# A selective-scan kernel: Softplus on ScalarE, a third decay buffer, a sixth state buffer

**Profile.** How to read it: one execution, slowest core, us unless ns; L and a number is a source line. 1 busy time by engine, 2 the same in 40 slices (tenths; PEclk the granted TensorE clock), 3 DMA queues, 4 the chain that set the end, 5 groups by cost and what they waited for, 6 DMA issues and landing times.

```text
span 1054.5 us, 17608 instructions; the slowest of 8 cores (1041.9 to 1054.5 us)
## 1 busy us (share of the span) xinstructions
PE 857.6 (81%) x6236; PEld 715.7 (68%) x6236; DVE 944.3 (90%) x957; ACT 944.4 (90%) x1801; POOL 738.3 (70%) x444
## 2 busy tenths in 40 slices
PE   3789888882588878988898888888878988897897
PEld 3678778781476757776676667676757776676775
DVE  3999999998888998899899889988998899898987
ACT  1988999899499999999999799999989999998984
POOL 0003000000699997999899879989997999899996
PEclk8977989896699999999999999999999999999999
DMA  8987989991013114212311321122113112111311
GB/s 250 336 259 255 293 276 307 337 298 30 21 40 82 41 40 102 71 41 68 105 41 41 91 82 41 49 83 81 41 50 109 54 42 88 45 41 40 100 52 60
DMA packets 40685, 118.16 MB, mean 112 GB/s; under 512 B 5043, under 2 KB 5043, under 8 KB 33430
## 3 DMA queue, kind: packets, MB, share of 16 engines
q1 hardware_dynamic: 40598, 117.04, 35.6%
HBM read 108.37 MB, written 8.65 MB: 111 GB/s over the span
## 4 chain that ended last, share of the span: by engine, by line
PE 26%; ACT 22%; POOL 18%; DVE 17%; issue 11%; DMA 3%; SPq 2%; DVEq 0%; POOLq 0%; ACTq 0%
POOL h L476 13%; PE BP L1125 10%; ACT bT L554 7%; ACT avals L560 6%; PE Y L1085 6%; DVE bT L865 5%; DVE h L919 5%; PE M L998 2%; ACT h L585 2%; PE Y L1103 2%; DMA duT<-in_L_attn_u 2%; DVE soft L782 2%; DVE xt L817 2%; POOL work L452 2%; POOL xq L458 2%
## 5 line engine op out<-in xcount | busy, mean ns | idle before, releaser
L476 POOL TENSOR_TENSOR h<-h,crep 128x1024 f32<-128x1024 f32 x256 | 604.3, 2373 | 36.5 <-DVE h L919 26.0
L1125 PE MATMUL BP<-ident,bT 128*128 128x128 f32 x2048 | 327.6, 284 | 101.0 <-DVE h L919 49.0
L554 ACT ACTIVATE bT<-duT,BT 128x512 f32<-128x512 f32 x512 | 362.9, 710 | 43.8 <-PE BP L1125 42.9
L1125 PEld LDWEIGHTS BP<-ident,bT 128*128 128x128 f32 x2048 | 230.6, 142 | 199.0 <-DVE h L919 103.2
L560 ACT ACTIVATE avals<-delta,Aneg 128x512 f32<-128x512 f32 x512 | 362.3, 709 | 0.1
L919 DVE TENSOR_TENSOR_SCAN h<-avals,state,BP 128x512 f32<-128x512 f32 x256 | 314.1, 1267 | 31.5 <-PE BP L1125 12.7
L919 DVE TENSOR_TENSOR_SCAN h<-avals,BP 128x512 f32<-128x512 f32 x256 | 302.6, 1210 | 40.2 <-ACT avals L560 23.0
L1085 PE MATMUL Y<-ident,h 128*128 128x128 f32 x2048 | 307.6, 274 | 6.4 <-POOL h L476 6.4
L1085 PEld LDWEIGHTS Y<-ident,h 128*128 128x128 f32 x2048 | 240.7, 141 | 7.8 <-POOL h L476 7.8
L474 POOL COPY state<-h 128x2 f32<-128x2 f32 x128 | 26.3, 206 | 123.2 <-DVE h L919 123.0
L446 POOL TENSOR_TENSOR delta<-soft,work 128x1024 f32<-128x1024 f32 x16 | 37.8, 2364 | 69.2 <-DVE work L791 69.2
(11 more groups left out here) (166 smaller groups left out, 1019.6 us busy)
## 6 DMA issues: line engine op xcount, KB each, us to landing
crep<-c_rows SPq DMA_DIRECT2D x128, 256.0 KB, 3.3
h<-in_L_attn_u SPq DMA_DIRECT2D x30, 1024.0 KB, 7.6
avals<-in_L_attn_u SPq DMA_DIRECT2D x22, 1024.0 KB, 8.7
duT<-in_L_attn_u SPq DMA_DIRECT2D x10, 1024.0 KB, 8.3
xt<-in_L_attn_u SPq DMA_DIRECT2D x8, 1024.0 KB, 7.1
out<-xt SPq DMA_DIRECT2D x8, 1024.0 KB, 6.0
work<-in_L_ffn_weight SPq DMA_DIRECT2D x1, 1024.0 KB
c_rows<-dbl SPq DMA_DIRECT2D x8, 32.0 KB, 6.9
```

What stands on the lines that cost most here:

```text
L476: g.tensor_tensor(hn, hn, crep[:, step % NCREP].unsqueeze(1).to_broadcast([P, NC // 2, L]), ALU.mult).then_inc(prod_done, 1)
L554: ins = a.activation(bT[:, s % 2, i], duT[:, q, i], ACT.Copy, scale=BT[:, q, i, n:n + 1])
L1125: last = t.transpose(BP[unit % NBP][:, j * P:(j + 1) * P], bT[:, buffer, j, c * P:(c + 1) * P], ident[:, :])
```

**Starting point.**

- time, median of 3 (lowest to highest): 1052.92 us (1048.76 to 1060.18)
- the profiled execution's own time: 1056.32 us
- span of its slowest core (others from 1041.9): 1054.5 us
- busy over the span: PE / DVE / ACT / POOL: 857.6 / 944.3 / 944.4 / 738.3 us
- 100 to 200 us: DVE / ACT / DMA share: 96.29 us / 94.59 us / 0.92
- the same piece of the chain of waits two chunks apart (L919): 584.09 and 781.47 us
- last scan ends, last instruction on Y's path starts: 1043.97 us, 1046.50 us

**Task.**

```python
xn = _layernorm(x)                                   # x: (32, 1024, 512)
x_dbl = xn @ W_x.T                                   # 64 + 16 + 16 columns
delta_r, Bm, Cm = split(x_dbl)
delta = softplus(delta_r @ W_dt.T + b_dt)
A = -exp(log_A)                                      # (512, 16)
h[t] = exp(delta[t] * A) * h[t-1] + delta[t] * Bm[t] * xn[t]     # 16 states a channel
y = sum over the states of h[t] * Cm[t], + xn * D_param
ffn = fake_quant_fp8(xn) @ fake_quant_fp8(weight).T + bias       # one scale for the whole tensor
return x + y + ffn
```

**Patch.** Delta is made by ScalarE's Softplus out of PSUM, four instructions a chunk; Abs, Exp, Ln, Identity, VectorE's `add_log` and `lose_one` and GpSimd's `add_delta` are gone. Softplus has a table set of its own, loaded ahead of soft0 and changed back behind soft3, and no decay is made between; 12 are made in slots 16 to 21, two in each, for slots 16 to 27. The memory of `soft` and half of `work` becomes a third buffer of decays and a sixth of h; LAG is 4. The input's landing ring has 7 places. Setup buffers move.

```diff
-LAG = 3
-NH = 5
+LAG = 4
+NH = 6
+NA = 3
+NB = 2
-LANDINGS = 6
+LANDINGS = 7
-XN_LOAD_AT = 7
-STORE_AT = 4
+XN_LOAD_AT = 8
+STORE_AT = 5
-... "pre0": 17, "pre1": 21, "pre2": 25, "pre3": 29,
+... "pre0": 17, "pre1": 18, "pre2": 22, "pre3": 23,
-          "abs0": 18, "exp0": 19, "log0": 20, "whole0": 22, "abs1": 22, "exp1": 23, "log1": 24,
-          "whole1": 26, "abs2": 26, "exp2": 27, "log2": 28, "whole2": 30, "abs3": 30, "exp3": 31, "log3": 32,
-          "whole3": 34, "BT": 40, ...
+          "soft0": 22, "soft1": 23, "soft2": 26, "soft3": 27,
+          "BT": 40, ...
+TWO_DECAYS = range(16, 22)
+NO_DECAY = range(22, 28)
-          "sum0": 21, "lost0": 23, "sum1": 25, "lost1": 27, "sum2": 29, "lost2": 31, "sum3": 33, "lost3": 35,
-TAKE_AT = [9, 10, 11, 12]
+TAKE_AT = [13, 14, 15, 16]
-POOL_AT = {7: ("add_delta", 0), 9: ("add_delta", 1),
-           11: ("round_up", 0), 12: ("round_up", 1), 13: ("round_back", 0), 14: ("round_back", 1)}
+POOL_AT = {7: ("round_up", 0), 9: ("round_up", 1), 11: ("round_back", 0), 13: ("round_back", 1)}
+def decays_at(slot):
+    if slot in TWO_DECAYS:
+        first = TWO_DECAYS.start + 2 * (slot - TWO_DECAYS.start)
+        return [first, first + 1]
+    return [] if slot in NO_DECAY else [slot]
...
+                elif what == "soft":
+                    if i == 0 and kind != "pro":
+                        a.preload_act_table_set("softplus")
+                    bank = take(kind, K, f"pre{i}")
+                    a.activation(delta[:, q, i], bank[:, :], ACT.Softplus).then_inc(delta_ready, 1)
+                    if i == NC - 1 and kind != "pro":
+                        a.preload_act_table_set("natural_log_exp_and_others")
...
-                        wait(act, scan_done, unit - 2 * NC + 1)
-                        if unit >= 2 * NC:
-                            decay(K, q, n, c)
+                        for local in decays_at(n * NC + c):
+                            ahead = K * (NS * NC) + local
+                            wait(act, scan_done, ahead - NA * NC + 1)
+                            if ahead >= 2 * NC:
+                                decay(K, q, *divmod(local, NC))
...
-    "pre": (lost_ready, NC),
+    "pre": (delta_ready, NC),
```

More of the change, by code:

```diff
@@ L42 @@
 PART_A, PART_B = 8, 60
-XN_LOAD_AT = 7
-STORE_AT = 4
-PE_AT = {"xnT0": 0, "xnT1": 2, "xnT2": 4, "xnT3": 6, "dbl": 8, "pre0": 17, "pre1": 21, "pre2": 25, "pre3": 29,
+XN_LOAD_AT = 8
+STORE_AT = 5
+PE_AT = {"xnT0": 0, "xnT1": 2, "xnT2": 4, "xnT3": 6, "dbl": 8, "pre0": 17, "pre1": 18, "pre2": 22, "pre3": 23,
          "BT": 37, "turn0": 46, "turn1": 49, "turn2": 52, "turn3": 55}
@@ L54 @@
 ACT_AT = {"xnT0": 2, "xnT1": 4, "xnT2": 6, "xnT3": 8, "dbl": 16,
[3 rows of a table removed]
+          "soft0": 22, "soft1": 23, "soft2": 26, "soft3": 27,
+          "BT": 40, "norm0": 50, "norm1": 53, "norm2": 56, "norm3": 59}
+TWO_DECAYS = range(16, 22)
+NO_DECAY = range(22, 28)
 DVE_AT = {"power0": 3, "power1": 5, "power2": 7, "power3": 8, "step": 14,
-          "sum0": 21, "lost0": 23, "sum1": 25, "lost1": 27, "sum2": 29, "lost2": 31, "sum3": 33, "lost3": 35,
           "turn0": 48, "turn1": 51, "turn2": 54, "turn3": 57}
-TAKE_AT = [9, 10, 11, 12]
-POOL_AT = {7: ("add_delta", 0), 9: ("add_delta", 1),
-           11: ("round_up", 0), 12: ("round_up", 1), 13: ("round_back", 0), 14: ("round_back", 1)}
+TAKE_AT = [13, 14, 15, 16]
+POOL_AT = {7: ("round_up", 0), 9: ("round_up", 1), 11: ("round_back", 0), 13: ("round_back", 1)}
 POOL_FIRST = {0: ("round_up", 0), 1: ("round_up", 1), 2: ("round_back", 0), 3: ("round_back", 1)}
@@ L70 @@
             17: ["xnT0", "xnT1"], 19: ["xnT2", "xnT3"], 21: ["dbl"], 23: ["BT", "pre0"], 25: ["pre1"],
-            29: ["pre2"], 31: ["pre3"], 38: ["turn0", "turn1"], 40: ["turn2", "turn3"]}
+            26: ["pre2"], 27: ["pre3"], 31: ["turn0", "turn1"], 33: ["turn2", "turn3"]}
 ACT_EARLY = {2: ["magnitude"], 5: ["WxT", "WdtT"], 11: ["wT0", "wT1"], 12: ["std"], 13: ["wT2", "wT3"],
              15: ["norm0", "norm1"], 16: ["norm2", "norm3"], 18: ["xnT0", "xnT1"], 20: ["xnT2", "xnT3"],
[3 rows of a table removed]
+             22: ["dbl"], 24: ["BT", "soft0"], 25: ["soft1"], 27: ["soft2"], 28: ["soft3"]}
 DVE_EARLY = {4: ["wmax"], 7: ["wmax_row"], 9: ["w_scale"], 10: ["part_A"], 13: ["rstd"], 14: ["w_power"],
-             15: ["w_step"], 16: ["diagonal"], 26: ["sum0"], 28: ["lost0", "sum1"], 30: ["lost1"],
-             32: ["sum2"], 34: ["lost2", "sum3"], 36: ["lost3"], 39: ["turn0", "turn1"], 41: ["turn2", "turn3"],
+             15: ["w_step"], 16: ["diagonal"], 32: ["turn0", "turn1"], 34: ["turn2", "turn3"],
              62: ["part_B"]}
+def decays_at(slot):
[3 more added lines that the diff above has]
+    return [] if slot in NO_DECAY else [slot]
 PROLOGUE = [name for names in PE_EARLY.values() for name in names] + ["amaxT", "amaxB"]
@@ L164, in build @@
         delta = sb("delta", [P, 2, NC, L])
-        soft = sb("soft", [P, NC, L])
         xn = sb("xn", [P, NC, D])
@@ L168, in build @@
         BT = sb("BT", [P, 2, NC, NS])
-        work = sb("work", [P, 2, NC, L])
-        expo = work[:, 0]
-        shift = lost = work[:, 1]
+        shift = sb("shift", [P, NC, L])
         xq = sb("xq", [P, 2, NC, L], BF16)
         dbl = sb("dbl", [P, L])
-        bT = sb("bT", [P, 2, NC, D])
-        avals = sb("avals", [P, 2, NC, L])
+        bT = sb("bT", [P, NB, NC, D])
+        avals = sb("avals", [P, NA, NC, L])
         h = sb("h", [P, NH, NC, L])
@@ L199, in build @@
         scales = sb("scales", [P, 8])
-        ring = [avals[:, 0], avals[:, 1], h[:, 0], h[:, 1], h[:, 2], duT[:, 1]]
+        ring = [avals[:, 0], avals[:, 1], h[:, 0], h[:, 1], h[:, 2], duT[:, 1], avals[:, 2]]
         groups = tiles // GROUP
@@ L235, in by_group @@
             return t.rearrange("p (g t) -> p g t", t=GROUP)
-        w_in = work[:, 0]
+        w_in = delta[:, 0]
         ones = xt[:, 2, 2, 0:P]
@@ L241, in build @@
         bias2 = xt[0:2, 2, 3]
[L242 to L245, removed]
+        bias_hi = xt[0:2, 2, 2]
+        Wx_in = xnT[0:RANK + 2 * NS, 0, 0, :]
+        Wdt_in = xnT[:, 0, 1, 0:NC * RANK].rearrange("p (c r) -> p c r", c=NC)
+        wTf = shift[:, :, :]
         def squares(b):
@@ L296, in build @@
         BT_ready = sem("BT_ready")
[L297 to L302, removed]
         delta_ready = sem("delta_ready")
@@ L439, in _ @@
             halves_of = [slice(0, NC // 2), slice(NC // 2, NC)]
[L441 to L446, removed]
             def round_up(Q, q, half):
@@ L458, in round_back @@
                 g.tensor_tensor(xq[:, q, cs], shift[:, cs], xq[:, q, cs], ALU.subtract).then_inc(xq_ready, 1)
-            stages = {stage.__name__: stage for stage in (add_delta, round_up, round_back)}
-            for half in range(2):
-                add_delta(0, 0, half)
+            stages = {stage.__name__: stage for stage in (round_up, round_back)}
             def body(kind, K, q):
@@ L512, in event @@
                 what, i = parts(name)
-                if what == "abs":
-                    wait(act, bias_ready, min(Q, 1))
                 if what == "xnT":
@@ L527, in event @@
                                  ACT.Copy).then_inc(BT_ready, 1)
-                elif what == "abs":
-                    if kind == "pro":
-                        wait(act, weights_turned, 6)
+                elif what == "soft":
+                    if i == 0 and kind != "pro":
+                        a.preload_act_table_set("softplus")
                     bank = take(kind, K, f"pre{i}")
[L532 to L542, removed]
+                    a.activation(delta[:, q, i], bank[:, :], ACT.Softplus).then_inc(delta_ready, 1)
+                    if i == NC - 1 and kind != "pro":
+                        a.preload_act_table_set("natural_log_exp_and_others")
             def make_bT(Q, q, n, i):
@@ L547, in make_bT @@
                 if i == 0:
-                    wait(act, b_ready, (s - 1) * NC)
+                    wait(act, b_ready, (s - NB + 1) * NC)
                     if n == 0:
@@ L553, in make_bT @@
                     act.wait_ge(duT_ready, NC * Q + i + 1)
-                ins = a.activation(bT[:, s % 2, i], duT[:, q, i], ACT.Copy, scale=BT[:, q, i, n:n + 1])
+                ins = a.activation(bT[:, s % NB, i], duT[:, q, i], ACT.Copy, scale=BT[:, q, i, n:n + 1])
                 if i == NC - 1:
@@ L558, in decay @@
             def decay(K, q, n, c):
-                a.activation(avals[:, n % 2, c], delta[:, q, c], ACT.Exp,
+                a.activation(avals[:, (K * NS + n) % NA, c], delta[:, q, c], ACT.Exp,
                              scale=Aneg[:, c, n:n + 1]).then_inc(a_ready, 1)
@@ L609, in early @@
                     a.activation(my_std, my_var, ACT.Sqrt).then_inc(std_ready, 1)
-                    a.preload_act_table_set("natural_log_exp_and_others")
+                    a.preload_act_table_set("softplus")
                 elif what == "norm":
@@ L628, in _ @@
                     early(name)
```

(20 more changed lines are left out.)

**Outcome.** New time over old: 0.970, so faster.

The changed kernel takes 1020.25 us (median of 4, 1020.07 to 1021.95) against 1050.84 us: 0.970 of the time before, 95% interval 0.963 to 0.976. In a second set of runs, beside other experiments, it was 0.966 (0.963 to 0.969). The predicted 1019 us was met, but its largest term was far off and others made up for most of it.

What follows compares the result with a forecast made beforehand. The prediction found no engine slack in the chunks, with ScalarE binding slots 16 to 35 and GpSimd leading later. Minus 33 us in chunks, minus 3 in the first stage and plus 2 at the end gave 1019 us, 8 in 10 within 1003 to 1038.

Steps and rivals of the forecast that it cites:

- its largest term: Chunk stage: a chunk falls from 98.7 to about 94 us, over seven chunks minus 33 us.
- All three engines lose nearly the same, so the chunk follows: Chunk stage: ScalarE loses net 4.7 us, VectorE 5.3, GpSimd 4.7; TensorE has room, so the chunk shortens to about 94.
- 98.7 to about 94 a chunk, seven chunks, minus 33 us: Chunk stage: each of the seven chunks that prepare a next one falls from 98.7 to about 94 us, minus 33.
- net minus 4.7 us on ScalarE: Per chunk: 16 instructions of about 0.6 us go, 4 come, minus 7.3 us; two table loads add 2.6.
- minus 3 us in the first stage, as DMA is busy too: Stretch the first delta leaves: VectorE and ScalarE are 95% busy, but DMA is too, so only minus 3 us.
- The longer end: End of the kernel: TensorE has one more state to add, 16 transposes at 0.114 us, plus 2 us.
- The table loads: ScalarE, each chunk: two loads of 1.28 us with no gap behind, plus 2.6 us.
- The doubled decays: Slots 16 to 19 take 7.9 us, some 1.2 us longer for bT; slots 24 to 35 fall to 4.9 a state.
- The third decay buffer and the sixth h buffer remove few waits: Chunk stage: the two added buffers remove few waits by themselves; no size was given.
- the strongest way to slower: Chunks: decay burst and table loads starve TensorE of bT by 2 us more each, 1068 us; slower by over 1%: 0.04.

**Why the prediction was right or wrong.**

**The main cause.** Delta's work left ScalarE and VectorE at the same time, both in the stage that reads the input and in the chunks. With VectorE's 8 operations a chunk put back alone, first to last scan took 770.8 us instead of 750.6; with 7 instructions put back on ScalarE, its net loss, 767.4; before the change it was 771.8. In the changed kernel either load by itself takes back 17 to 20 of the 21 us, so the gain as measured needs both. GpSimd's put back cost 3.6 us there and 2.1 at the end, and the third decay buffer taken away nothing (749.4). In the first stage ScalarE's load put back cost 3.4 us and VectorE's 3.1, one profile each.

**How far that goes.** The gain lies in slots 20 to 47, 4.4 us a chunk, and either load put back costs only 1.0 us a chunk there. The rest of its cost, 1.8 us a chunk with ScalarE's and 2.4 with VectorE's, falls in slots 8 to 19. There VectorE's operation for the quantization step (the bf16 TENSOR_SCALAR) then lasts 1.9 to 2.7 us beside a product of GpSimd in every second chunk, where the change mostly has 0.7 to 0.9, and TensorE's clock is down for 27 to 31 us in six chunks instead of 12 to 14. With VectorE's and GpSimd's loads put back together, by operations that disturbed each other, slots 20 to 47 lost 4.2 of their 4.4 us and slots 8 to 19 only 0.5 more. No run puts one load back alone without the trouble in slots 8 to 19, so what either relief is worth by itself is not shown.

**"All three engines lose nearly the same, so the chunk follows": right in substance, least for GpSimd.** Busy times a chunk went from 92.8 to 89.2 us on ScalarE, 88.8 to 83.9 on VectorE, 91.1 to 86.1 on GpSimd, and the chunk from 96.8 to 93.5 by the medians of three quiet cores. The time came where ScalarE had been busy 0.99 of slots 24 to 35 (20.9 to 15.7 us, by the trace of one core), as said; 4 decays of that stretch are made ahead of it, and slots 16 to 35 together went from 33.1 to 29.6 us. Elsewhere other limits held: slots 36 to 47, with TensorE busy 16.4 of 16.9 us and GpSimd 16.88, and slots 48 to 63, with ScalarE, VectorE and GpSimd all full, did not move, with 5 us a chunk less on two of them.

**The term "98.7 to about 94 a chunk, seven chunks, minus 33 us" was mis-sized: it measured minus 17 by the cores' medians, minus 21 on the core looked at.** The 94 came true (93.5 to 94.7). The 98.7 was read on the slowest core, whose chunks take 97 and 99 to 100.5 us in turn; on most others they take 96.6 to 97.2, and the seventh 94.8. In its long ones VectorE's step operation took 2.81 to 2.85 us beside GpSimd instead of 0.67, and in two of three TensorE's clock fell. A second error sits in "net minus 4.7 us on ScalarE": it took durations of 0.6 us for instructions that are followed by the next after 0.48 to 0.54 us, so 16 old ones less 4 new ones are some 6.3 us and not 7.3; the net was minus 3.6. And slots 8 to 19 grew from 18.7 to 20.2 us: the forecast knew of 1.2 us for slots 16 to 19, held by its net figure, and of nothing in slots 8 to 15. Y is now taken out of PSUM at slots 13 to 16, and these operations of VectorE stand around its step operation; TensorE then waits 2.2 us and more, and its clock falls for 12 to 14 us in all, against 0 before and 0 with the takes back at 9 to 12. But that kernel's slots 8 to 19 take 20.7 us without any fall of the clock, with 2.0 to 2.4 us for the step operation in every chunk, so the late takes are not shown to be what costs the time; what would avoid both wasn't tried.

**The term "minus 3 us in the first stage, as DMA is busy too" was mis-sized: minus 9.5 us by the cores' medians in the first pair, 6.4 in the second set of the change.** DMA did not set the pace by itself: ScalarE's and VectorE's old loads, put back alone, cost 3.4 and 3.1 us, while a landing place less cost 3 us at most.

**The other terms.** The longer end was forecast at plus 2 us and measured 1.2 to 1.7. The last chunk was taken to give nothing and gave 3.9 us: on the core looked at its first 16 slots went from 25.3 to 21.4 us. The table loads cost 1.30 us each, close to the forecast 1.28, and a Softplus 0.59 us by duration, 0.49 to the next instruction. The doubled decays were forecast at 7.9 us for slots 16 to 19; on the core looked at they took 5.6 to 5.7 in four chunks and 7.0 and 7.2 in the two where the clock fell, and slots 20 to 23, with both Softplus and a load, 7.6 to 7.9. "The third decay buffer and the sixth h buffer remove few waits" held: without the third decay buffer scans took 749.4 us, and with five state buffers and LAG 3 they took 756.4, 5.7 more, of which 1 us came back at the end.

**The sum.** The forecast was minus 3, minus 33 and plus 2, minus 34 in all. Measured by the cores' medians were minus 9.5, minus 17.3, minus 3.9 for the last chunk and plus 1.3, minus 29.4 in all, and 30.6 us in the measured times. That the time was met is luck in part: the chunks fell 16 us short, and the first stage and the last chunk gave 6 and 4 us more than forecast.

**The range and the strongest way to slower.** That the burst of decays would starve TensorE of bT came in a small part only: slots 16 to 23 grew by 1.7 us a chunk, against 5.3 us won in the twelve slots behind them. (Its 1068 us stand 15 us above the time before, where 2 us in each of seven chunks are 14.)

**What to carry to other kernels.**

Where two engines are both near full, work taken from one alone may buy little: put each engine's old load back by itself in the new kernel, with operations that disturb the other engines no more than the old ones did, and see which stretch it fills and in which stretch the time is lost, as the two can differ. Read the period of a loop on several cores, and cost short instructions by their distance from start to start. Behind every operation that can stand between two links of a chain, look at TensorE's idle time and the granted clock after it: here gaps of 2 to 3 us were paid a second time at the lower clock.

**What the runs showed of the hardware.**

VectorE's operation with two f32 operands in SBUF took 0.67 us, or 2.35 when a GpSimd operation on SBUF had begun 0.08 us earlier; GpSimd's product took 2.7 us instead of 2.37 when VectorE's came first. A bf16 TENSOR_SCALAR of 128x2048 within SBUF, 0.67 us where it got in between two products, took up to 3.10 us beside one product and 5.24 us, once before the change, beside two. A reduction that reads one operand took 0.66 us and left the products at 2.37. The Trainium skill (SBUF — State Buffer, SBUF: two separate sides) calls the ports that VectorE and GpSimd share "an exclusive lock, not a bandwidth split", held for the whole instruction by whichever starts first. The rows agree: with VectorE's load put back, the TENSOR_SCALAR that began at 580.07 us ended at 582.75, 0.55 us behind the product that had begun before it and ended at 582.20.

TensorE's granted clock fell from 1.00 to 0.54 (2.4 GHz to near 1.2) behind a wait of 2.2 us and within one of 3.3 us, which followed stretches with 0.87 of its time busy, and was back at 1.00 some 3 to 7 us later. With LAG 3 and the takes at 9 to 12 it stayed at 1.00 through chunks 2 to 7.
